# A one-layer vision transformer layer: products and magnitudes of the last tile interleaved, values through DRAM in halves, a new order on four engines

## The edit

Six things change. The values are stored and loaded in two halves: the loads of the first two tiles' values follow their stores, before tiles 3 and 4 are stored. `norm2` ends with the largest magnitude, and the steps that need the power from GpSimd become `scale_input`, called later. In the last tile the two products are taken before the second magnitude, with a column of its own for each largest value. The last tile's lifts go to `rs` (`g2n`) and no longer wait for the rounding of the tile before. The class row's spread largest value goes to bank 1, with the waits that this needs. And the lists of calls on TensorE, VectorE, ScalarE and GpSimd are put in a new order.

```diff
         g2m = rc[:, :, :, :].rearrange("p a j n -> p (a j n)")
+        g2n = rs[:, :, :, :].rearrange("p a j n -> p (a j n)")
...
+            vg = v_dram[0:TOK, :].rearrange("(b n) (g d) -> g n b d", n=N, g=G)
+
+            def store_values(t):
                 sp.wait_ge(v_ready, t + 1)
                 if t == 0:
                     sp.dma_start(v_dram[TOK:TOK + 1, :].rearrange("a (h n) -> (a h) n", n=P),
-                                 v_sb[0:2 * QR:QR, 0, 0:P]).then_inc(v_stored, 16)
+                                 v_sb[0:2 * QR:QR, 0, 0:P]).then_inc(v_stored[0], 16)
                 else:
-                    sp.dma_start(v_dram[(t - 1) * P:t * P, :], v_sb[:, t, :]).then_inc(v_stored, 16)
+                    sp.dma_start(v_dram[(t - 1) * P:t * P, :], v_sb[:, t, :]).then_inc(v_stored[(t - 1) // 2], 16)
+
+            def load_values(half):
+                bs = slice(half * B // 2, (half + 1) * B // 2)
+                for g in range(G):
+                    k0, d0 = g // 2 * D + g % 2 * S, g % 2 * D
+                    sp.dma_start(vb[k0 + 1:k0 + S, bs, d0:d0 + D],
+                                 vg[g, :, bs, :]).then_inc(vb_loaded[1 + half], 16)
+
+            store_values(0)
+            store_values(1)
+            store_values(2)
             sp.wait_ge(vb_zero, 1)
-            sp.wait_ge(v_stored, 16 * (TILES + 1))
-            vg = v_dram[0:TOK, :].rearrange("(b n) (g d) -> g n b d", n=N, g=G)
+            sp.wait_ge(v_stored[0], 16 * 3)
             for g in range(G):
                 k0, d0 = g // 2 * D + g % 2 * S, g % 2 * D
                 sp.dma_start(vb[k0:k0 + 1, :, d0:d0 + D],
                              v_dram[TOK:TOK + 1, g * D:(g + 1) * D].unsqueeze(1)
                              .broadcast_to([1, B, D])).then_inc(vb_loaded[0], 16)
-            for half in range(2):
-                bs = slice(half * B // 2, (half + 1) * B // 2)
-                for g in range(G):
-                    k0, d0 = g // 2 * D + g % 2 * S, g % 2 * D
-                    sp.dma_start(vb[k0 + 1:k0 + S, bs, d0:d0 + D],
-                                 vg[g, :, bs, :]).then_inc(vb_loaded[1 + half], 16)
+            load_values(0)
+            store_values(3)
+            store_values(4)
+            sp.wait_ge(v_stored[1], 16 * 2)
+            load_values(1)
...
                 for half in range(2):
-                    if half and ORDER[k - 1] == 0:
-                        pe.wait_ge(scale2_ready, k)
...
+                pe.wait_ge(oT_ready, 8)
+                nc.tensor.matmul(bank[1][:, 0:P], ones[:, :], g_diag[:, :], start=True, stop=True)\
                     .then_inc(largest_psum, 1)
...
-                    last = nc.tensor.transpose(bank[LAST_BANK[j]][:, c * P:(c + 1) * P], g2m[:, cols], eyef[:, :])
+                    last = nc.tensor.transpose(bank[LAST_BANK[j]][:, c * P:(c + 1) * P], g2n[:, cols], eyef[:, :])
...
+                if k == 1:
+                    pe.wait_ge(scale2_ready, 3)
...
             mix(2)
             scores(3)
             scores(4)
+            attend_out(2, (h1_ready, 2))
             transpose_xq(0, (proj_read, 9))
-            attend_out(2, (h1_ready, 2))
             transpose_probs(3, (pT_ready, 2))
             gate_up(0)
             mix(3)
             transpose_xq(1, (sg_ready, 1))
             transpose_probs(4, (pT_ready, 3))
+            attend_out(3, (h1_ready, 3))
             gate_up(1)
-            attend_out(3, (h1_ready, 3))
             transpose_xq(2, (sg_ready, 3))
             mix(4)
             gate_up(2)
+            attend_out(4, (h1_ready, 4))
+            transpose_xq(3, (sg_ready, 5))
             transpose_g2(0, (pT_ready, 4))
-            attend_out(4, (h1_ready, 4))
-            spread_largest(2)
-            down(0, (oT_ready, 8))
-            transpose_xq(3, (sg_ready, 5))
-            transpose_g2(1, (g2T_ready, 2))
             gate_up(3)
             transpose_xq(4, (sg_ready, 7))
+            transpose_g2(1, (g2T_ready, 2))
+            spread_largest(2)
             gate_up(4)
+            transpose_g2(2, (h1_ready, 5))
+            down(0, (oT_ready, 8))
             down(1, (oT_ready, 8))
-            transpose_g2(2, (h1_ready, 5))
             transpose_g2(3, (g2T_ready, 4))
             down(2, (h1_ready, 5))
             down(3, (down_read, 1))
...
-                link(nc.vector.tensor_reduce(z[:, 0:1], dx[0:n, k % 2, :], AX_X, ALU.max,
-                                             apply_absolute_value=True))
+                nc.vector.tensor_reduce(z[:, 0:1], dx[0:n, k % 2, :], AX_X, ALU.max,
+                                        apply_absolute_value=True).then_inc(largest_input, 1)
+
+            def scale_input(k):
+
+                t = ORDER[k]
+                n = P
+                z = q1[0:n, t, :]
                 dve.wait_ge(rstd2_ready, k + 1)
+                dve.wait_ge(largest_input, k + 1)
...
                 m = z[:, 6:7]
-                for half in range(2):
+                largest = (z[:, 0:1], z[:, 7:8])
+
+                def product(half):
                     cols = slice(half * 512, (half + 1) * 512)
                     dve.wait_ge(gu_psum, 2 * k + half + 1)
                     dve.wait_ge(sg_ready, 2 * k + half + 1)
                     nc.vector.tensor_tensor(g2[0:n, k % 2, cols], bank[3 + 2 * half][0:n, :],
                                             sg[0:n, k % 2, cols], ALU.mult).then_inc(g2_ready, 1)
+
+                def magnitude(half):
+                    cols = slice(half * 512, (half + 1) * 512)
                     dve.wait_ge(g2_ready, 2 * k + half + 1)
-                    link(nc.vector.tensor_reduce(z[:, 0:1], g2[0:n, k % 2, cols], AX_X, ALU.max,
-                                                 apply_absolute_value=True))
-                    link(nc.vector.tensor_scalar(m, z[:, 0:1], 1.0 / QMAX, m if half else z[:, 2:3],
-                                                 ALU.mult, ALU.max))
+                    nc.vector.tensor_reduce(largest[half], g2[0:n, k % 2, cols], AX_X, ALU.max,
+                                            apply_absolute_value=True).then_inc(largest_ready, 1)
+
+                product(0)
+                magnitude(0)
+                product(1)
+                dve.wait_ge(largest_ready, 1)
+                nc.vector.tensor_scalar(z[:, 1:2], largest[0], 1.0 / QMAX, z[:, 2:3], ALU.mult, ALU.max)\
+                    .then_inc(bound_ready, 1)
+                magnitude(1)
+                dve.wait_ge(bound_ready, 1)
+                dve.wait_ge(largest_ready, 2)
+                link(nc.vector.tensor_scalar(m, largest[1], 1.0 / QMAX, z[:, 1:2], ALU.mult, ALU.max))
                 nc.vector.reciprocal(z[:, 3:4], m).then_inc(scale2_ready, 1)
...
-                dve.wait_ge(g2q_ready, 2 * TILES - 1 + j // 2)
-                nc.vector.tensor_scalar(g2m[:, cols], g2[:, 0, cols], z[:, 3:4], MAGIC, ALU.mult, ALU.add)\
+                nc.vector.tensor_scalar(g2n[:, cols], g2[:, 0, cols], z[:, 3:4], MAGIC, ALU.mult, ALU.add)\
...
             rotate(8)
+            rotate(9)
             clip(0, 0)
-            rotate(9)
-            clip(0, 1)
             norm2(0)
             mask_scores(3)
+            clip(0, 1)
             mask_scores(4)
             clip(1, 0)
+            scale_input(0)
             sum_exps(3)
+            sum_exps(4)
             clip(1, 1)
-            sum_exps(4)
             norm2(1)
+            scale_input(1)
             gate_product(0)
             norm2(2)
             product_scale(0)
+            scale_input(2)
+            norm2(3)
             gate_product(1)
-            clip(2, 0)
+            scale_input(3)
             product_scale(1)
-            norm2(3)
             gate_product(2)
             largest_of_class(2)
+            clip(2, 0)
             clip(2, 1)
+            norm2(4)
+            scale_input(4)
+            gate_product(3)
             product_scale(2)
-            norm2(4)
-            gate_product(3)
             product_scale(3)
             last_product()
...
             exps(2)
             copy_pT(1)
+            lift_weights(1, 0)
+            copy_oT(1)
             round_weights(0, 0)
-            copy_oT(1)
             copy_pT(2)
-            lift_weights(1, 0)
             round_weights(0, 1)
             round_weights(1, 0)
             copy_oT(2)
             lift_weights(1, 1)
+            exps(3)
             round_weights(1, 1)
-            exps(3)
             exps(4)
+            lift_weights(2, 0)
             copy_xqT(0)
             nc.scalar.activation(ahead[:, :], mask_sb[:, 0:1], ACT.Silu)
             copy_pT(3)
             silu(0)
-            lift_weights(2, 0)
+            copy_oT(3)
             copy_xqT(1)
-            copy_oT(3)
+            lift_weights(2, 1)
             copy_pT(4)
-            round_weights(2, 0)
+            lift_product(0)
             silu(1)
-            lift_weights(2, 1)
-            lift_product(0)
             copy_xqT(2)
```

(55 more changed lines are left out.)

## The program it belongs to

```python
h = patches(x) @ W.T + b + pos_emb                       # 32 x 16 x 256, from 768 inputs
h = concatenate([cls_tok, h], axis=1)                    # 32 x 17 x 256
h = h + attention(layernorm(h))                          # 16 query heads, 4 key heads of 64, rotary, causal
h = h + ffn(layernorm(h))

def act_quant(x):                                        # one scale for each token
    scale = 127.0 / clip(max(abs(x), axis=-1), 1e-5)
    return clip(round(x * scale), -128, 127) / scale
def weight_quant(w):                                     # one scale for each matrix
    scale = 1.0 / clip(mean(abs(w)), 1e-5)
    return clip(round(w * scale), -1, 1) / scale
def bitlinear(x, w): return act_quant(x) @ weight_quant(w).T
def ffn(y): return bitlinear(silu(bitlinear(y, w_gate)) * bitlinear(y, w_up), w_down)   # 1024 inner
```

## The kernel as it stood

| what | value |
|---|---|
| time, median of 3 runs (lowest to highest) | 88.12 us (87.76 to 89.01) |
| the profiled execution: its own time; its span | 88.84 us; 87.0 us |
| TensorE busy (weight loads beside it) | 78.2 us, 90% (64.8 us) |
| ScalarE busy | 62.1 us, 71% |
| VectorE busy | 60.3 us, 69% |
| GpSimd busy | 52.9 us, 61% |
| granted TensorE clock, mean | 0.993 |

### Profiler output for the unedited kernel

The page is one execution under the profiler, slowest core; times in us unless marked ns, Lnnn a source line. Parts: engine busy times, 40 slices in busy tenths (PEclk is TensorE's granted clock), DMA queues, the critical chain, the costliest instruction groups (busy, mean ns, idle before and its releaser), DMA issues.

```text
span 87.0 us, 2277 instructions
## 1 busy us (share of the span) xinstructions
PE 78.2 (90%) x852; PEld 64.8 (75%) x852; DVE 60.3 (69%) x162; ACT 62.1 (71%) x102; POOL 52.9 (61%) x80
## 2 busy tenths in 40 slices
PE   5999999999999999998999999999999996949900
PEld 5978887699999989987779884748798842527500
DVE  1210028687999997799628997889998789987320
ACT  2302052969899879994996979999977877978700
POOL 7936946999899932198963293542149556365700
PEclk9999999999999999999999999999999999999997
DMA  2999999999740210254000000000000000010142
GB/s 49 334 316 384 417 415 431 422 422 422 293 144 23 78 68 10 50 124 87 0 0 8 0 0 0 11 0 0 0 8 0 0 0 0 7 57 0 42 76 85
DMA packets 5985, 10.40 MB, mean 120 GB/s; under 512 B 2868, under 2 KB 4182, under 8 KB 5462
## 3 DMA queue, kind: packets, MB, share of 16 engines
q1 hardware_dynamic: 5692, 10.05, 32.1%
q10 hardware_dynamic: 282, 0.20, 0.7%
HBM read 9.17 MB, written 1.08 MB: 118 GB/s over the span
## 4 chain that ended last, share of the span: by engine, by line
PE 59%; DVE 7%; POOL 7%; ACT 6%; DMA 6%; issue 6%; SPq 5%; DVEq 0%; POOLq 0%
PE bank L512 14%; PE bank L410 12%; PE bank L345 10%; PE bank L454 5%; PE bank L392 4%; PE bank L519 4%; DMA vb<-v_scratch 4%; SPq L265 3%; PE bank L317 3%; DMA v_scratch<-v_sb 2%; POOL rstd L1179 2%; SPq L272 2%; POOL sc L1205 2%; PE bank L295 2%; POOL g2q L1260 1%
## 5 line engine op out<-in xcount | busy, mean ns | idle before, releaser
L410 PE MATMUL bank<-wo_sb,oT 128*128 128x256 f32 x64 | 14.6, 381 | 0.2 <-ACT oT L992 0.2
L1179 POOL TENSOR_TENSOR rstd<-rstd,mhalf 128x2 f32<-128x2 f32 (+2 forms) x10 | 6.7, 674 | 11.4 <-DVE rstd L720 8.1
L410 PEld LDWEIGHTS bank<-wo_sb,oT 128*128 128x128 f32 x64 | 11.9, 190 | 2.0 <-issue 0.4
L512 PE MATMUL bank<-xw_sb 128*128 128x256 f32 x48 | 12.2, 418 | 0.0
L512 PEld LDWEIGHTS bank<-xw_sb 128*128 128x128 f32 x48 | 10.2, 216 | 1.6
L1260 POOL TENSOR_SCALAR g2q<-rc 128x512 bf16<-128x512 f32 x6 | 3.7, 617 | 6.7 <-ACT rc L1043 6.5
L658 DVE TENSOR_TENSOR rc<-bank,tab_sb 128x512 f32<-128x512 f32 x10 | 6.7, 673 | 1.3 <-POOL qr L1197 0.7
L934 ACT ACTIVATE y_sb<-h_sb,rstd 128x256 f32<-128x256 f32 (+1 forms) x5 | 3.0, 602 | 6.4 <-DVE rstd L636 6.4
L1197 POOL TENSOR_TENSOR qr<-rc,rs 128x256 f32<-128x256 f32 x8 | 6.7, 833 | 0.8 <-DVE rs L658 0.7
L658 DVE TENSOR_TENSOR rs<-bank,tab_sb 128x512 f32<-128x512 f32 x10 | 6.8, 678 | 0.0
L345 PE MATMUL bank<-yT_hi,wq_hi 128*128 128x256 f32 x32 | 6.7, 290 | 0.0
(11 more groups left out here) (153 smaller groups left out, 210.5 us busy)
## 6 DMA issues: line engine op xcount, KB each, us to landing
xw_sb<-in_xw SPq DMA_DIRECT2D x6, 384.0 KB, 5.5
wq_sb<-in_wq SPq DMA_DIRECT2D x2, 512.0 KB, 8.8
raw_gate<-in_w_gate SPq DMA_DIRECT2D x1, 1024.0 KB, 10.5
raw_up<-in_w_up SPq DMA_DIRECT2D x1, 1024.0 KB, 12.5
raw_down<-in_w_down SPq DMA_DIRECT2D x1, 1024.0 KB, 14.4
wo_sb<-in_wo SPq DMA_DIRECT2D x1, 1024.0 KB, 17.0
wvk_sb<-in_wvk SPq DMA_DIRECT2D x1, 512.0 KB, 7.8
v_scratch<-v_sb SPq DMA_DIRECT2D x4, 128.0 KB
```

The source lines that it names most:

```text
L410: last = nc.tensor.matmul(bank[7][:, 0:C], oT[:, t % 2, k // R, k % R, :], wo_sb[:, k // R, k % R, :], start=k == 0, stop=k == 2 * R - 1)
L512: last = nc.tensor.matmul(bank[t - 1][:, 0:C], xw_sb[:, c, tcols(t)], xw_sb[:, c, TOK:TOK + C], start=c == 0, stop=c == FC - 1)
L1179: nc.gpsimd.tensor_tensor(rstd[0:n, t, i, 1 + i:2 + 2 * i], rstd[0:n, t, i, 0:1 + i], mhalf[0:n, 0:1 + i], ALU.pow).then_inc(done, 1)
```

## Timing with the edit

Faster: a run takes 1.0% less time than it did.

| what | before | changed |
|---|---|---|
| time, median (lowest to highest), 6 runs each | 88.14 us (87.76 to 89.01) | 87.25 us (87.05 to 88.17) |
| the profiled execution: its own time; its span | 88.84; 87.0 us | 88.17; 85.9 us |
| TensorE busy | 78.2 us | 78.2 us |
| granted TensorE clock, mean | 0.993 | 0.997 |

The changed kernel takes 0.990 of the time of the kernel before, with a 95% interval of 0.986 to 0.994: 0.9 us less. In all ratios here, runs more than 1.5% above the fastest of their kernel are left out. TensorE does the same work at the same clock, so what changed is waiting.

A forecast was written before the change was run, and what follows sets the result against it. The prediction took TensorE to bound most of the kernel and a chain across three engines its end. It summed 88.1 - 0.4 (values) - 0.9 (end) = 86.8 us, in 8 of 10 cases between 85.3 and 88.4 us.

The forecast's parts named there:

- The first term, the values: Before the first mixing: storing and loading values in halves removes the wait for the load of vb; 0.4 of 0.57 us.
- The second term, the end: Last tile: earlier addition and projection plus interleaving, limited by the fourth tile's copy on ScalarE; 0.9 of 1.2 us counted.
- The addition: Last tile on VectorE: taken before the class row's magnitude, with projection 0.5 us earlier; up to 1.6 us, about 0.9 left.
- The fourth place: Before the last transposes: ScalarE's copy for the fourth tile, 78.48 us, 1.07 us long, moves less; 0.9 of 1.2 us counted.
- The interleaving: Last tile, between last product and its reciprocal: interleaving hides two short steps, 0.3 us.
- The buffer of its own for the lifts: Last tile's lifts: the separate buffer gives nothing, as its wait had ended before.
- The way to the other side: First gate product and a later tile: ScalarE and VectorE delay TensorE about 1 us; 89.2 us, over 2% slower with 0.10.

## Afterwards

### Why the prediction was right, and where it was not

Forecast were 86.8 us and a gain of 1.3 us; measured are 87.25 us and 0.9 us. The direction is right and the size near. Of the two terms the first holds; the second, the end, came by the profiles to less than half of its size and for another reason than the one given, so that part of the agreement is luck.

**The main cause.** The 0.9 us have two sources that lie far apart. The first: the values of the first two tiles go through DRAM on their own, so that TensorE's first mixing no longer waits for the load. That piece shrank from 1.56 to 1.12 us, and with this part of the change alone the kernel took 87.56 instead of 88.39 us. The second: the stores of the output that come before the last one leave earlier, so the time from the issue of the last store to the end of the span fell from 3.83 to 3.23 us. With one scaling on ScalarE put back behind the last tile's lifts, so that these stores come late again, it was 3.72 us, and the kernel took 88.03 us against 88.22 of the kernel before.

**The first term, the values: right.** It was counted as 0.4 us, from TensorE's idle time of 0.57 us in that stretch, and measured 0.44 us. It was also said rightly that it lies on the path: with the halves alone the 42.65 us behind the mixing stayed 42.65 us.

**The second term, the end: wrong in mechanism.** The prediction let the last tile's addition come 1.6 us earlier, took 0.7 us off for a magnitude of the class row that was moved behind it ("which leaves about 0.9"), added 0.3 us for interleaving products and magnitudes, took 0.3 us off for what stands before the last transposes, and ended there. Counted from the first mixing, so that the first term is not in it twice:

| step | forecast, us | measured, us |
|---|---|---|
| the last tile's addition | 1.6 earlier | 0.89 earlier |
| from there to the last product | 0.7 longer | 1.23 longer |
| from there to its reciprocal | 0.3 shorter | 0.53 shorter |
| from there to the last addition | 0.3 longer | 0.40 longer |
| after the issue of the last store | nothing | 0.60 shorter |
| sum | 0.9 gained | 0.39 gained |

- The addition. 1.1 of the 1.6 us were VectorE's delay in front of it, the other 0.5 an earlier attention product on TensorE. The product did end 0.5 us earlier on the clock (67.95 instead of 68.46), but the first mixing starts 0.62 us earlier, and counted from there the product comes 0.11 us later: the new order brought it nothing.
- GpSimd's list. The power of the last tile, which waits for VectorE until 69.35 us, stands ahead of the sums that the fourth silu needs; ScalarE waited 0.75 us for them and TensorE 0.56 us for ScalarE. With just these two calls exchanged the way from the addition to the last product took 0.51 us less, which leaves 0.72 of the 1.23 us, near the 0.7 forecast; the way from the first mixing to the last addition took 42.35 instead of 42.86 us, and the kernel 86.69 us against 88.39 of the kernel before. The prediction named the work of TensorE, VectorE and ScalarE only.
- The fourth place. TensorE projects the class row and the fourth place down before it transposes the last tile, and both projections wait behind the transposition of the fourth place's product. They start 38.42 us after the first mixing before and 38.55 us in the changed kernel. There they run until 79.91 us, while the reciprocal of the last tile is ready at 78.44. The prediction saw that a copy for the fourth place stands before the last transposes and moves less, but let 0.9 us pass it; counted from the mixing, the copy came 0.14 us later. No run puts these projections elsewhere in the list, so what that would bring is open.
- The interleaving saves 0.51 us at the reciprocal, more than was counted, but with product and magnitude in sequence again the last addition came just 0.08 us later.

In all, the kernel became 0.21 us longer from the first mixing to the last addition, 42.86 instead of 42.65 us. What made up for it was a term that the sum did not have: the 0.60 us after the last store's issue. The sum ended with the last transposes and said nothing of the stores, so that this piece came to its aid was luck.

**The buffer of its own for the lifts** was said to bring nothing, because the wait that it takes away had ended before. The trace of before agrees: GpSimd's rounding of the fourth place, which the lifts had to wait for, ended at 77.99 us, and they started at 79.28. It was not tried alone.

**The way to the other side** (TensorE starved ahead of the first gate product and again at a later tile) came in its second half only: TensorE was busy 3.73 of 4 us from 52 to 56, before 3.85, and 3.97 from 56 to 60, before 3.87. But from 68 to 72 us it was busy 3.00 instead of 3.85 us, and the 0.56 us wait in there goes back to GpSimd's list, not to a weight lift.

What stays open is how the gain splits to better than 0.3 us: by medians the halves alone bring 0.83 us and all the rest 0.72 us, together more than the whole change, and the pieces of the profiles bring 0.44, -0.21 and 0.60.

### What to carry to other kernels

Where each engine has a fixed list, an early start is worth only what every list behind it lets through: look for the call that waits for the moved work and stands ahead of something urgent, on the least busy engine too, for here GpSimd, busy 61% before, cost half a microsecond. A last tile that is made faster gains nothing while work of the tile before it stands in front of it in one of the lists: here that was two down projections on TensorE, and what made them start earlier by 0.5 us brought the end forward by 0.5 us. And the sum for the end of a kernel has to go on past the last instruction: a small result that is scaled and stored before the last tile, rather than beside it, made the time after the last store's issue 0.5 us shorter here without one instruction less.

### What the runs showed of the hardware

The time from the issue of the last 128 KB store to the end of the span is no constant: 3.83, 3.92 and 3.72 us with 178, 174 and 174 packets of the other queue still to move, 3.55 us with 147, and 3.23 us with 142. Three more kernels with the stores of the changed one had 3.44 us with 150, 3.16 us with 142 and 3.20 us with 144. How much of it the 32 class rows make and how much the distance to the store before is not told apart.

The start of a kernel is not steady either: with the same instructions up to there, the copy of the first probabilities came at 38.40 and at 37.28 us with the order of before, and from 37.57 to 38.22 us with the new one. That is a spread as large as the whole effect studied, so single profiles of such kernels are to be compared from a landmark on and not from zero.
